# Patch embedding and its layer norm four blocks ahead of the projections instead of two, without 30 filler matmuls

### What is the reference?

```python
h = patches @ W.T + b + pos_embed                  # (8, 1024, 64)
n = layernorm(h)
q, k, v = n @ Wq.T + bq, n @ Wk.T + bk, n @ Wv.T + bv
# reshaped, an attention head is one block of 128 positions: 1024 rows (position, slice of
# 8 features) of 64 numbers (image, feature of the slice)
q = softmax(q, axis=-1)                            # over the 64 numbers of a row
k = softmax(k, axis=-2)                            # over the 1024 rows of the block
context = einsum('bhnd,bhne->bhde', k, v)          # 64 x 64 for each block
h = h + back(einsum('bhnd,bhde->bhne', q, context))
n = layernorm(h)
mask = top2(n @ Wg + bg)                           # of 8 experts
h = h + sum_e mask_e * (gelu(n @ W1[e] + b1[e]) @ W2[e] + b2[e])
```

### Which lines change?

The lead of embedding and layer norm over the projections becomes a constant, AHEAD = 4, in the step ranges and stages of all engines, so there are eleven steps instead of nine. The waits that keep the embedding and the transposed tokens apart in their PSUM bank follow the lead. The 30 filler matmuls that TensorE issued in step -1, behind the embedding of block 1 and ahead of the transposition of block 0, are removed. Which engine centres a block (VectorE for blocks 0 and 1, GpSimd from block 2 on) stays.

```diff
--- before.py
+++ after.py
@@ -209,7 +209,8 @@
 
 
 
-        STEPS = range(-2, NH - 1)
+        AHEAD = 4
+        STEPS = range(-AHEAD, NH - 1)
         LAST = NH - 1
 
         def at_block(stage, g):
@@ -349,9 +350,9 @@
                     .then_inc(xn_ready, 1)
 
             for s in STEPS:
-                at_block(centre1, s + 2)
+                at_block(centre1, s + AHEAD)
                 at_block(values_bias, s)
-                at_block(normalise1, s + 2)
+                at_block(normalise1, s + AHEAD)
             values_bias(LAST)
 
             pool.wait_ge(rounded, 6)
@@ -454,7 +455,7 @@
                 at_block(keys_max_copy, s)
                 at_block(values, s)
                 at_block(tokens1, s + 1)
-                at_block(squares1, s + 2)
+                at_block(squares1, s + AHEAD)
                 at_block(exp_keys, s)
                 at_block(queries_copy, s)
                 if s == 3:
@@ -663,16 +664,16 @@
                 at_block(keys_max, s)
                 at_block(keys_inverse, s - 1)
                 at_block(keys_diagonal, s)
-                at_block(embed, s + 2)
-                at_block(sum1, s + 2)
+                at_block(embed, s + AHEAD)
+                at_block(sum1, s + AHEAD)
                 at_block(keys_minus_max, s)
-                at_block(mean1, s + 2)
+                at_block(mean1, s + AHEAD)
                 at_block(queries_sum, s)
                 at_block(attended, s - 1)
-                at_block(squares_sum, s + 2)
+                at_block(squares_sum, s + AHEAD)
                 at_block(queries_inverse, s)
-                at_block(variance, s + 2)
-                if s == -2:
+                at_block(variance, s + AHEAD)
+                if s == -AHEAD:
 
                     dve.wait_ge(bias_rounded, 2)
                     nc.vector.scalar_tensor_tensor(out=bias_rows[:], in0=bias_round[:].bitcast(F32),
@@ -844,8 +845,8 @@
 
                 if g:
                     pe.wait_ge(h_ready, g)
-                    if g >= 2:
-                        pe.wait_ge(xnt_ready, g - 1)
+                    if g >= AHEAD:
+                        pe.wait_ge(xnt_ready, g - AHEAD + 1)
                 for b in range(4):
                     mm = nc.tensor.matmul(ps[:, B_EMB, :].rearrange("c (q b e) -> c b q e", q=2, b=4)[:, b],
                                           pt[:, b, g, :], w_bd[:, 0, :], start=True, stop=True)
@@ -853,7 +854,7 @@
 
             def transpose_tokens(g):
                 pe.wait_ge(xn_ready, g + 1)
-                pe.wait_ge(h_ready, min(g + 2, NH))
+                pe.wait_ge(h_ready, min(g + AHEAD, NH))
                 if g:
                     pe.wait_ge(xnt_ready, g)
                 for b in range(4):
@@ -942,9 +943,7 @@
                 at_block(project_keys, s)
                 at_block(context, s - 1)
                 at_block(keys_max, s)
-                at_block(embed, s + 2)
-                if s == -1:
-                    keep_clock(30, B_CTX)
+                at_block(embed, s + AHEAD)
                 at_block(project_values, s)
                 at_block(keys_max_spread, s)
                 at_block(transpose_tokens, s + 1)
```

### What did one profiled run look like?

One profiled execution on the slowest core, in us unless ns is written; L12 is line 12 of the kernel. 1 busy time (PEld: TensorE's weight loads), 2 busy tenths in 40 slices (PEclk: granted clock), 3 DMA queues, 4 the chain that ended last, 5 costly groups with the idle time before them and its releaser, 6 DMA issues.

```text
span 270.0 us, 4983 instructions
## 1 busy us (share of the span) xinstructions
PE 247.7 (92%) x1544; PEld 159.5 (59%) x1544; DVE 180.6 (67%) x539; ACT 143.9 (53%) x263; POOL 82.2 (30%) x98
## 2 busy tenths in 40 slices
PE   6388689999999867999999999999999999999993
PEld 5277679999998867544544455445445444444440
DVE  1587279999997577766866776776776686665222
ACT  1061144557855723567457557656656647646540
POOL 8112536567762540332033033033023123110000
PEclk9779799999999997999999999999999999999999
DMA  7991011100153000000000000000000000000101
GB/s 140 234 180 46 37 39 40 41 13 32 39 184 167 2 0 4 1 0 19 2 19 19 0 19 19 0 19 19 15 5 19 19 0 19 19 1 19 23 0 39
DMA packets 18959, 10.25 MB, mean 38 GB/s; under 512 B 11950, under 2 KB 17710, under 8 KB 18816
## 3 DMA queue, kind: packets, MB, share of 16 engines
q1 hardware_dynamic: 16704, 8.88, 13.4%
q10 hardware_dynamic: 2112, 1.05, 2.0%
q0 software_dynamic: 128, 0.13, 0.2%
HBM read 5.86 MB, written 4.19 MB: 37 GB/s over the span
## 4 chain that ended last, share of the span: by engine, by line
PE 65%; DVE 15%; POOL 6%; ACT 5%; issue 4%; DMA 3%; DVEq 0%; POOLq 0%
PE ps L999 24%; PE ps L991 13%; PE ps L992 11%; PE ps L1011 4%; DMA w_rows<-in_L_attn_Wv_dram 3%; PE ps L976 3%; PE ps L819 2%; POOL xc L328 2%; PE ps L969 2%; DVE s L581 2%; DVE kdiag L617 2%; ACT x_sb L412 2%; DVE qmax L593 2%; DVE s L566 2%; DVE h_sb L559 1%
## 5 line engine op out<-in xcount | busy, mean ns | idle before, releaser
L503 ACT ACTIVATE hid<-ps 128x1024 f32<-128x1024 f32 x64 | 65.5, 1023 | 48.7 <-PE ps L992 47.3
L999 PE MATMUL ps<-hid,w_sb 128*64 128x512 f32 x256 | 69.0, 618 | 0.1
L991 PE MATMUL ps<-xhl,w_hh 128*128 128x512 f32 x128 | 56.4, 440 | 1.3 <-ACT xm L493 1.3
L992 PE MATMUL ps<-xm,w_aug 82*128 82x512 f32 x128 | 50.5, 395 | 0.0
L363 POOL TENSOR_TENSOR rstd<-var,minus_half 128x4 f32<-128x4 f32 x16 | 16.1, 1007 | 108.7 <-DVE var L719 103.5
L991 PEld LDWEIGHTS ps<-xhl,w_hh 128*128 128x128 f32 x128 | 24.3, 190 | 19.0 <-ACT hid L503 13.0
L999 PEld LDWEIGHTS ps<-hid,w_sb 128*64 128x64 f32 x256 | 12.6, 134 | 23.7 <-issue 22.7
L870 PE MATMUL ps<-w_bd,x_pt 128*128 128x128 f32 x192 | 26.7, 285 | 0.0
L870 PEld LDWEIGHTS ps<-w_bd,x_pt 128*128 128x128 f32 x192 | 26.0, 201 | 0.7
L992 PEld LDWEIGHTS ps<-xm,w_aug 82*128 82x128 f32 x128 | 24.4, 191 | 2.8
L493 ACT ACTIVATE xm<-ps 18x128 fp32r<-18x128 f32 x64 | 17.1, 267 | 14.2 <-PE ps L982 13.6
(11 more groups left out here) (112 smaller groups left out, 396.5 us busy)
## 6 DMA issues: line engine op xcount, KB each, us to landing
residual_by_patch<-h_sb SPq DMA_DIRECT2D x8, 256.0 KB, 2.0
h<-residual_by_patch SPq DMA_DIRECT2D x1, 2048.0 KB, 8.0
out_dram<-xc SPq DMA_DIRECT2D x16, 128.0 KB, 2.0
x_sb<-in_x_dram ACTq DMA_DIRECT2D x4, 256.0 KB, 7.7
x_sb<-in_x_dram SPq DMA_DIRECT2D x4, 256.0 KB, 8.9
w_raw<-in_L_ffn_W_dram SPq DMA_DIRECT2D x2, 256.0 KB
posb<-in_L_tok_pos_embed_dram SPq DMA_DIRECT2D x1, 256.0 KB, 10.4
aug_raw<-in_L_ffn_W_dram SPq DMA_DIRECT2D x1, 256.0 KB
```

The lines of the kernel that those rows point to most:

```text
L503: nc.scalar.activation(hid[:, pair % 2], ps[:, at:at + 2, :], ACT.Gelu).then_inc(hid_ready, 1)
L991: nc.tensor.matmul(ps[:, bank, :], w1_hh[:, e, :], xhl[p][:], start=True, stop=False)
L992: mm = nc.tensor.matmul(ps[:, bank, :], w_aug[:, e * HID:(e + 1) * HID], xm[p][:], start=False, stop=True)
L999: mm = nc.tensor.matmul(ps[k * E:(k + 1) * E, B_DOWN, :], w2_sb[:, 2 * pair + k, :], hid[:, pair % 2, k, :], start=False, stop=(pair == 3) ...
```

### How long did it take before?

| what | value |
|---|---|
| time, median of 3 runs | 271.51 us (271.25 to 271.8) |
| span of the profiled execution | 270.0 us |
| TensorE busy | 247.7 us (92%) |
| VectorE busy | 180.6 us (67%) |
| ScalarE busy | 143.9 us (53%) |
| GpSimd busy | 82.2 us (30%) |
| granted TensorE clock, 26 to 38 us | 0.86 |
| granted TensorE clock, 46 to 93 us | 1.00 |
| embedding's addition on VectorE (L559), in the chain | 0.61 us |
| transposition of block 0 (L860) and its copy (L416) | 0.66 us, 0.60 us |
| projections of block 6 begin, of block 7 begin | 76.74 us, 83.89 us |

### Faster or slower?

Change in run time: +2.1%.

The changed kernel took 276.89 us (median of four executions, 276.01 to 278.74) against 271.45 us; the ratio is 1.0207, 95% interval 1.0165 to 1.0248. It is slower by 5.4 us. The profiled execution of the changed kernel is its longest (278.74 us, span 276.3); its fastest had a span of 274.2 us.

What follows compares the result with a forecast made beforehand. The prediction saw full steps of 7.60 us with TensorE busy throughout and VectorE 6.93 us. Adding 6.6 us in front and subtracting 3.3 us from the late steps, 271.5 + 6.6 - 3.3 = 274.8 us, range 272.9 to 276.9.

Steps and rivals of the forecast that it cites:

- the front: Steps before block 0's projections: two more steps of norm alone, a serial round making the projections begin 6.6 us later.
- the late steps: Steps 4, 5 and 6, without norm work: about 6.35 us each instead of 7.60, 7.60 and 7.15, gaining 3.3 us.
- Full steps: Attention steps with a block's embedding and norm: stay at 7.6 us, only their number falling from six to four.
- The projections begin 6.6 us later: Block 0's projections, after the serial norm round and block 3's addition: start at 36.4 us instead of 29.75.
- The filler's removal: The 30 matmuls before block 0's transposition overlapped a wait for GpSimd: removal gains nothing, TensorE starting cold in both kernels.
- The rival: Late steps fall to VectorE's 4.7 us, TensorE's records being stretched: about 8.2 us saved, 269.9 us; chance of faster 0.09.
- The expert stage: The part from 107 us on, after attention: forecast as unchanged.

### Why the kernel became slower, and where the prediction was right and wrong

The main cause is the front. The layer norm of a block is a chain over three engines, 5.42 us from one block's variance to the next when GpSimd centres. With four blocks ahead TensorE transposes block 0 only when VectorE has added block 3's position embedding, and that stands behind block 2's variance, so the norms of blocks 1 and 2 are over before the first projection begins. It began 12.09 us after block 0's variance instead of 4.86: the third block of lead costs 1.80 us of this, as a kernel with three blocks ahead shows (6.66), and the fourth, with block 2's whole round, 5.43. Block 3's round runs beside the projections. The first keys' maximum came 16.02 us after block 0's variance instead of 8.95, so 7.07 us were lost; 1.49 us came back in the late steps. 5.58 us is that sum, 5.4 us the measured loss. With fillers that keep TensorE busy between the embeddings, four blocks ahead took 274.85 us, so up to 2.0 us of the loss are the colder clock's, and about 3.3 are the lead's. In that kernel, moving the centring of blocks 2 and 3 from GpSimd to VectorE (with 16 fillers fewer, as the waits were shorter) shortened the rounds and brought the time from 274.85 to 272.79 us, beside 271.5 for the kernel before. Taking only the 30 filler matmuls out of the kernel before gave 271.97 us, ratio 1.0009.

- **Full steps, in which a block is embedded and normalised beside the projections, stay at 7.6 us.** Right. The keys' maxima of blocks 1 to 4 stand at 47.45, 55.06, 62.66 and 70.26 us. The norm's round trip lies in the step of its own embedding however far ahead that runs.
- **The projections begin 6.6 us later (36.4 us).** Right in mechanism: they began at 36.01 us instead of 29.75, by the rounds that were named. Counted from block 0's variance, which came 0.97 us earlier in this trace, it is 7.23 us, so the term was 0.6 us small (0.5 by the keys' maximum, 7.07). The transposition of block 0, put at 0.66 us, ran cold and took 1.09.
- **The filler's removal changes nothing, as TensorE starts at its low clock in both kernels.** Right for two blocks ahead (271.97 us). Four ahead the clock was put at nothing and was not: in the kernel before, it was at its full rate until about 30 us, and in the changed one at the low rate from 26 us on. The colder TensorE costs 0.58 us in the front, shown by filling the waits with matmuls.
- **The late steps give back 3.3 us.** Wrong, and the largest miss of the sum: 1.49 us came back. The step that failed is "TensorE loses only the embedding, 0.9 us, and its gaps: about 6.35 us". TensorE had no gaps to lose. Its records in a full step fill 7.60 us, and without the embedding steps 5 and 6 take 6.83 and 6.85, with a chain of work on TensorE alone. Taking 0.48 us of bias matmuls out of a late step brought it to 6.39 us, so TensorE does set this pace. Nor did step 4 become a late step at once: its start inherits the late sum of squares of the last block, as step 6 did before, and it took 7.20 us where 6.35 was forecast. Steps 4, 5 and 6 gave back about 0.4, 0.8 and 0.3 us where 1.25, 1.25 and 0.8 were forecast.
- **The rival, late steps at VectorE's own 4.7 us.** They took 6.83 us or more. Its condition, that TensorE's records are stretched, is refuted by the run that leaves the bias matmuls out: VectorE's work was unchanged in it and the step still fell.
- **The expert stage is unchanged.** Its work is, its time was not in the profiled execution: 163.95 us from its first matmul (112.35 us) to the end of the span, instead of 162.27, with a clock of 0.74 in its first 6.6 us.

The direction and the cause were right; the size was short, 3.3 us forecast against 5.4 measured. The sum misses 0.5 us in the front and 1.8 us in the late steps, together 2.3; the measured loss is only 2.1 us larger than forecast.

What stays open: why the median of the kernel kept warm (four blocks ahead, waits filled with matmuls) lies 2.0 us under that of the changed kernel when the marks up to the end of attention differ by 0.5. The two medians come from different sets of runs, and the intervals of their ratios overlap. The mean granted clock was 0.978 to 0.998 in five of its six executions and 0.954 to 0.960 in those of the changed kernel, so the clock behind the attention is a likely part; that is argued and not shown, as no trace places it.

### What carries over to other kernels?

A longer lead moves work from full steps into steps that have nothing else to do. Price one such step by its chain over all engines (here 5.42 us for the fourth block of lead, 1.80 for the third, whose chain took the place of another wait), and what it frees by the busiest engine that is left (here 0.75 us a step), not by the engine that was relieved. Here VectorE's wait for the norm lay inside the step, and full steps took 7.60 us with two, three and four blocks of lead: look first whether the wait to be hidden crosses a step. When a change moves idle time of TensorE, compare marks in the trace beside the total, as the clock behind it shifts too.

### What did the runs show of the hardware that was not expected?

The stretch from the end of attention to the end of the span holds the same instructions in all kernels, and in six traces it took 175.62 us (twice), 177.03 to 177.23 (three times) or 178.87, by where the low clock fell. Three kernels, in windows that hold the handover and the first groups of experts (busy us and instructions of TensorE, its weight loads, VectorE, ScalarE, GpSimd; then granted clock, DMA share and GB/s): three blocks ahead; before; after (two windows).

```profile
93.00:113.00 20.00, 16.48 (x116) 12.98 (x114) 15.20 (x53) 8.83 (x18) 6.45 (x9) 1.00 0.01 2
```

```profile
93.00:108.00 15.00, 11.48 (x84) 10.76 (x83) 10.89 (x35) 4.89 (x13) 3.79 (x5) 0.89 0.01 2
```

```profile
97.40:112.40 15.00, 11.48 (x84) 10.76 (x84) 11.08 (x35) 4.89 (x13) 3.80 (x5) 0.89 0.01 2
112.40:119.00 6.60, 6.60 (x23) 3.56 (x25) 5.06 (x20) 2.41 (x4) 2.17 (x3) 0.74 0.02 4
```

At full clock throughout, the handover to the first expert matmul took 13.29 us; with a low stretch among its fillers 14.9; and when the low stretch reached the experts' first group, these took 1.7 us more. TensorE was busy 11.5 us of 15 in the handover of both the kernel before and the one after, so the same work met the drop at different places. The Trainium skill (TensorE: Matmul & The Clock Gate, Part 1) says that the clock has two levels, 1.2 and 2.4 GHz, follows how busy TensorE has been, and changes at a different place from run to run of one kernel. The traces agree: in the changed kernel the granted clock reads 0.50 from 26 to 38 us, after TensorE had been busy 0.27 us in the 2 us from 22 us on, and 1.00 from 40 to 42 us; and executions of the kernel before had mean clocks from 0.965 to 0.985.

A VectorE instruction of 64 x 64 elements (the keys' diagonal) took 0.88 us in steps 1 to 4, where it stands beside GpSimd's scaling, and 0.25 us in steps 5 and 6, where GpSimd has none. The changed kernel, timeline, blocks 4 and 6:

```profile
71.55 1.04 POOL L347 TENSOR_TENSOR xc<-xc,rstd 128x512 f32<-128x512 f32 x1
71.76 0.88 DVE L618 TENSOR_SCALAR kdiag<-ident,kmax 64x64 f32<-64x64 f32 x1
...
85.81 0.25 DVE L618 TENSOR_SCALAR kdiag<-ident,kmax 64x64 f32<-64x64 f32 x1
```

It ends 0.05 us behind GpSimd's instruction. The Trainium skill (SBUF — State Buffer, Who interferes with whom) says that such an instruction can need the port pair that VectorE shares with GpSimd, and that whoever comes second waits for the other to finish; the trace agrees, with 0.63 us in each of the steps 1 to 4. In steps 5 and 6 that time was free and still gave nothing, as TensorE set their pace.
